# Row normalisation of a decoder's first body spread among its score masks, with another order of the first transfers

## What was changed

VectorE normalises pair 0 and pair 1 ahead of the first body, each as soon as its own rows are in, and pairs 2 and 3 among the four score masks of that body. In that body the first score mask stands ahead of both reciprocals, and the second reciprocal behind the second mask. The clearing of the padded v tile moves behind the statistics of pair 0. The loop over pairs is gone on VectorE and GpSimd. GpSimd computes the deviations of pairs 2 and 3 behind its work for the first body. The rows of pair 0 are the first transfer, then the constants and the weights of q, k and v with their biases; the rows of pair 1, some vectors, and the rows of pairs 2 and 3 follow. ScalarE waits for the zeroed rows in DRAM behind its score copies and not ahead of them. The first body alone has the new order of masks; all later bodies run as before.

```diff
--- before.py
+++ after.py
@@ -365,6 +365,7 @@
     qkv_w_in, wo_in, w1_in, w2_in = sem("qkv_w_in"), sem("wo_in"), sem("w1_in"), sem("w2_in")
     bvo_in, ln1_in, ln2_in = sem("bvo_in"), sem("ln1_in"), sem("ln2_in")
     dve_step, pool_step, act_step = sem("dve_step"), sem("pool_step"), sem("act_step")
+    first_step = sem("first_step")
     var_ready, rstd_ready = sem("var_ready"), sem("rstd_ready")
     h_ready, hbuf_ready, xb_ready = sem("h_ready"), sem("hbuf_ready"), sem("xb_ready")
     ht_done, ht_out = sem("ht_done"), sem("ht_out")
@@ -426,15 +427,36 @@
 
     @block.sync
     def _(sp):
-        sp.dma_start(const, t["consts"]).then_inc(const_in, 16)
-        for p in range(PAIRS):
+        def rows_in_pair(p):
             sp.dma_start(xst[:, TT * p:TT * p + TT, :],
                          t["x"][p * W:(p + 1) * W, :].rearrange("(t p) d -> p t d", p=P)).then_inc(x_in[p], 16)
-        def layer_weights(l, first):
+
+        def square(tile, name, l, done):
+            sp.dma_start(tile, t[name][l].rearrange("(k p) n -> p k n", p=P)).then_inc(done, 16)
+
+        def first_weights():
+
+            rows_in_pair(0)
+            sp.dma_start(const, t["consts"]).then_inc(const_in, 16)
+            square(wq, "L0_attn_Wq", 0, qkv_w_in)
+            sp.dma_start(qkb, t["qk_bias"][0]).then_inc(qkv_w_in, 16)
+            square(wk, "L0_attn_Wk", 0, qkv_w_in)
+            square(wv, "L0_attn_Wv", 0, qkv_w_in)
+            rows_in_pair(1)
+            sp.dma_start(vecs[:, V_BV:V_G1, :], t["rows"][0, V_BV:V_G1].partition_broadcast(P)).then_inc(bvo_in, 16)
+            rows_in_pair(2)
+            rows_in_pair(3)
+            square(wo, "L0_attn_Wo", 0, wo_in)
+            square(w1, "L0_attn_W1", 0, w1_in)
+            sp.dma_start(b1, t["b1_cols"][0]).then_inc(w1_in, 16)
+            sp.dma_start(vecs[:, V_G1:V_B2, :], t["rows"][0, V_G1:V_B2].partition_broadcast(P)).then_inc(ln1_in, 16)
+            sp.dma_start(w2, t["L0_attn_W2"][0].rearrange("(m p) n -> p m n", p=P)).then_inc(w2_in, 16)
+            sp.dma_start(vecs[:, V_B2:, :], t["rows"][0, V_B2:].partition_broadcast(P)).then_inc(ln2_in, 16)
+
+        def layer_weights(l):
 
             def after(sem, per_pair):
-                if not first:
-                    sp.wait_ge(sem, l * PAIRS * per_pair)
+                sp.wait_ge(sem, l * PAIRS * per_pair)
 
             after(v_done, 2)
             for tile, name in ((wq, "L0_attn_Wq"), (wk, "L0_attn_Wk"), (wv, "L0_attn_Wv")):
@@ -453,11 +475,10 @@
             sp.dma_start(b1, t["b1_cols"][l]).then_inc(w1_in, 16)
             after(down_done, 2)
             sp.dma_start(w2, t["L0_attn_W2"][l].rearrange("(m p) n -> p m n", p=P)).then_inc(w2_in, 16)
-            if not first:
-                sp.wait_ge(h_ready, 2 * PAIRS + 2 * l * PAIRS)
+            sp.wait_ge(h_ready, 2 * PAIRS + 2 * l * PAIRS)
             sp.dma_start(vecs[:, V_B2:, :], t["rows"][l, V_B2:].partition_broadcast(P)).then_inc(ln2_in, 16)
 
-        layer_weights(0, True)
+        first_weights()
 
         sp.wait_ge(zero_ready, 1)
         for q in range(4):
@@ -472,7 +493,7 @@
             sp.dma_start(dst, t[name]).then_inc(w_in_2, 16)
         sp.dma_start(rows2, t["rows2"].partition_broadcast(P)).then_inc(w_in_2, 16)
         with sp.Fori(1, L) as l:
-            layer_weights(l, False)
+            layer_weights(l)
 
         def context(p, first, more, done):
             sp.dma_start(first, t["ctxT"][0:P, ts(p, W)]).then_inc(done, 16)
@@ -556,15 +577,10 @@
         nc.gpsimd.memset(zero, 0.0).then_inc(zero_ready, 1)
         hold(pool, const_in, 16)
 
-        step.enter()
         deviations(1, 0, TT)
         pool.wait_ge(h_ready, 2)
         nc.gpsimd.tensor_copy(hbuf, hst[:, 0:TT, :]).then_inc(hbuf_ready, 1)
-        with pool.Fori(1, PAIRS) as p:
-            step.at(p)
-            deviations(p + 1, 0, TT)
-        step.at(PAIRS)
-        step.enter()
+        deviations(2, 0, TT)
 
         def layer(n, attn, ffn, end, after):
             m = n - 1
@@ -592,6 +608,10 @@
                 if ffn:
                     hold(pool, r1_ready, 2 * m + 2)
                 nc.gpsimd.tensor_tensor(xb, hst[:, ts(p, TT), :], row(V_BO, TT), ALU.add).then_inc(xb_ready, 1)
+            if not ffn:
+                for p in range(2, PAIRS):
+                    deviations(p + 1, 0, TT)
+                step.enter()
             if ffn:
                 more = 0
                 if end is not None:
@@ -726,11 +746,11 @@
                     act.wait_ge(sc_done, 4 * (BLOCKS * n + block) + g + 1)
                     nc.scalar.copy(scm[:, (4 * block + g) % SLOTS, :, :], pa[g][:, :].rearrange("p (h q) -> p h q", h=4)).then_inc(sco_ready, 1)
 
-            if not ffn:
-                act.wait_ge(zeroed, 16 * 4)
             if attn:
                 scores_copied(0)
                 scores_copied(1)
+                if not ffn:
+                    act.wait_ge(zeroed, 16 * 4)
                 if after is not None:
                     for k in range(KC):
                         input_evacuated(n + 1, k)
@@ -1028,37 +1048,30 @@
         step = Steps(dve, dve_step)
         v = nc.vector
 
-        def normalise(n, c, src, dst):
-
-            for i, one in enumerate(src):
-                last = v.bn_stats(out=stats[:, c + i, :], in_=one)
-            step.apart(last)
-            for i in range(len(src)):
-                last = v.bn_aggr(out=mv[:, c + i, :], in_=stats[:, c + i, :])
+        first = Steps(dve, first_step)
+
+        def first_statistics(p):
+            dve.wait_ge(x_in[p], 16)
+            for i in range(TT):
+                last = v.bn_stats(out=stats[:, i, :], in_=xst[:, p * TT + i, :])
+            first.apart(last)
+            for i in range(TT):
+                last = v.bn_aggr(out=mv[:, i, :], in_=stats[:, i, :])
             last.then_inc(var_ready, 1)
-            dve.wait_ge(rstd_ready, n)
-            for i, one in enumerate(src):
-                last = v.tensor_scalar(dst[i], one, mv[:, c + i, 0:1], rstd[:, c + i:c + i + 1], ALU.subtract, ALU.mult)
-            return last
-
+
+        def first_normalised(p):
+            dve.wait_ge(rstd_ready, p + 1)
+            for i in range(TT):
+                last = v.tensor_scalar(hst[:, p * TT + i, :], xst[:, p * TT + i, :], mv[:, i, 0:1], rstd[:, i:i + 1], ALU.subtract, ALU.mult)
+            last.then_inc(h_ready, 2)
+
+        first_statistics(0)
         step.after(v.memset(vpad, 0.0))
+        step.enter()
         dve.wait_ge(const_in, 16)
-        step.enter()
-
-        def first_rows(p):
-            step.at(p)
-            at = [bass.ds(p * TT + i, 1) for i in range(TT)]
-            normalise(p + 1, 0, [xst[:, j, :].rearrange("p a d -> p (a d)") for j in at],
-                      [hst[:, j, :].rearrange("p a d -> p (a d)") for j in at]).then_inc(h_ready, 2)
-
-        dve.wait_ge(x_in[0], 16)
-        first_rows(0)
-        for p in range(1, PAIRS):
-            dve.wait_ge(x_in[p], 16)
-        with dve.Fori(1, PAIRS) as p:
-            first_rows(p)
-        step.at(PAIRS)
-        step.enter()
+        first_normalised(0)
+        first_statistics(1)
+        first_normalised(1)
 
         def end_statistics(pair):
 
@@ -1158,9 +1171,14 @@
                                                po[s][:, ts(i, D)].rearrange("p (h e) -> p h e", h=H),
                                                vecs[:, V_BV, :].rearrange("p (h e) -> p h e", h=H), ALU.add)
                     last.then_inc(vaug_ready, 1)
+
+            def inverse(c):
+                dve.wait_ge(den_out, 2 * n + c + 1)
+                step.after(v.reciprocal(rden[:, c, :], rden[:, c, :]))
+
+            if attn and ffn:
                 for c in range(KC):
-                    dve.wait_ge(den_out, 2 * n + c + 1)
-                    step.after(v.reciprocal(rden[:, c, :], rden[:, c, :]))
+                    inverse(c)
 
             def mask_scores(tile):
                 block = 3 * (tile // 2) + 2 * (tile % 2)
@@ -1207,6 +1225,21 @@
                 return
             if end is not None:
                 end_statistics(end)
+            if attn and not ffn:
+                mask_scores(0)
+                inverse(0)
+                first_statistics(2)
+                mask_scores(1)
+                first_normalised(2)
+                inverse(1)
+                mask_scores(2)
+                first_statistics(3)
+                divide(0)
+                first_normalised(3)
+                mask_scores(3)
+                divide(1)
+                assert step.n == ATTN_STEPS
+                return
             if attn:
                 mask_scores(0)
             if end is not None:
```

## What the kernel has to compute

```python
def _ln(x, g, b):
    m = jnp.mean(x, axis=-1, keepdims=True)
    v = jnp.var(x, axis=-1, keepdims=True)
    return (x - m) * jax.lax.rsqrt(v + LN_EPS) * g + b

for l in range(L):                       # L = 4
    q = (x @ Wq[l] + bq[l]).reshape(B, S, H, HD)     # 16 heads of 16
    k = (x @ Wk[l] + bk[l]).reshape(B, S, H, HD)
    v = (x @ Wv[l] + bv[l]).reshape(B, S, H, HD)
    att = _causal_linear_attention(elu(q) + 1, elu(k) + 1, v)
    x = x + att.reshape(B, S, Dm) @ Wo[l] + bo[l]
    y = x = _ln(x, g1[l], be1[l])
    y = jax.nn.gelu(y @ W1[l] + b1[l], approximate=False) @ W2[l] + b2[l]
    x = _ln(x + y, g2[l], be2[l])
...
x = x + _L0_attn_ref(_layernorm(x, axis=-1), ...)
```

## Baseline

| What | Value |
|---|---|
| median of 3 runs | 2440.91 us |
| lowest and highest run | 2438.87 and 2442.47 us |
| span of the profiled execution | 2439.1 us |
| TensorE matmul busy | 2070.7 us, 85% |
| VectorE busy | 1749.3 us, 72% |
| ScalarE busy | 1053.5 us, 43% |
| GpSimd busy | 291.1 us, 12% |
| DMA | 102.79 MB, mean 42 GB/s |

### Its profile

One profiled execution on the slowest core, in us unless ns is written; L12 is line 12 of the kernel. 1 busy time (PEld: TensorE's weight loads), 2 busy tenths in 40 slices (PEclk: granted clock), 3 DMA queues, 4 the chain that ended last, 5 costly groups with the idle time before them and its releaser, 6 DMA issues. The chain is left out here.

```text
span 2439.1 us, 33598 instructions
## 1 busy us (share of the span) xinstructions
PE 2070.7 (85%) x12304; PEld 1268.9 (52%) x12304; DVE 1749.3 (72%) x2604; ACT 1053.5 (43%) x1646; POOL 291.1 (12%) x332
## 2 busy tenths in 40 slices
PE   4999999999999999884669778988798888669994
PEld 3666666666666666541224444444444445546662
DVE  6677777777777788769999989989899984210002
ACT  1222222222222222338666876576758842212220
POOL 1111111111111111100000000010010001310005
PEclk8999999999999999997869888978799996769997
DMA  6000000000000100011111110111101102103333
GB/s 235 2 1 18 27 26 1 18 27 26 1 18 27 31 1 1 1 56 41 52 41 36 42 52 24 37 41 35 35 24 54 52 18 78 44 20 108 108 116 112
DMA packets 57485, 102.79 MB, mean 42 GB/s; under 512 B 7828, under 2 KB 39087, under 8 KB 56832
## 3 DMA queue, kind: packets, MB, share of 16 engines
q1 hardware_dynamic: 54272, 93.67, 11.6%
q0 software_dynamic: 3072, 7.28, 1.0%
HBM read 87.10 MB, written 14.94 MB: 42 GB/s over the span
## 5 line engine op out<-in xcount | busy, mean ns | idle before, releaser
L1983 PE MATMUL pa<-arena 128*128 128x512 f32 x512 | 303.1, 722 | 93.4 <-DVE arena L1499 93.1
L1491 DVE TENSOR_TENSOR_SCAN arena<-arena 128x1024 f32<-128x1024 f32 x128 | 292.3, 2284 | 9.4 <-ACT arena L885 9.0
L1713 PE MATMUL po<-arena 128*128 128x256 f32 x960 | 224.2, 385 | 0.0
L1983 PEld LDWEIGHTS pa<-arena 128*128 128x128 f32 x512 | 102.7, 220 | 227.2 <-DVE arena L1499 125.8
L1703 PE MATMUL pa<-arena 128*128 128x512 f32 x480 | 212.4, 594 | 4.0 <-ACT arena L705 3.7
L553 POOL TENSOR_SCALAR arena<-arena 128x2 f32<-128x2 f32 (+1 forms) x92 | 27.7, 301 | 1513.9 <-DVE arena L1355 835.5
L1171 DVE TENSOR_TENSOR arena<-pa,arena 128x512 f32<-128x512 f32 x256 | 158.6, 681 | 67.3 <-PE pa L1661 67.2
L727 ACT COPY arena<-pa 128x512 f32<-128x512 f32 x128 | 65.7, 600 | 324.9 <-PE pa L1661 324.9
L869 ACT ACTIVATE arena<-arena 128x510 f32<-128x510 f32 x256 | 170.5, 717 | 59.4 <-DVE arena L1491 51.3
L1713 PEld LDWEIGHTS po<-arena 128*128 128x128 f32 x960 | 176.8, 189 | 32.8 <-issue 6.0
L1618 DVE TENSOR_TENSOR arena<-po,arena 128x512 f32<-128x512 f32 x16 | 11.1, 692 | 243.3 <-PE po L2252 217.5
(11 more groups left out here) (255 smaller groups left out, 3685.8 us busy)
## 6 DMA issues: line engine op xcount, KB each, us to landing
arena<-bc_rows SPq DMA_DIRECT2D x64, 512.0 KB, 4.4
arena<-in_L_ffn_W SPq DMA_DIRECT2D x16, 1024.0 KB, 7.3
arena<-in_L_attn_W SPq DMA_DIRECT2D x8, 1024.0 KB, 5.5
rows_to_experts<-arena SPq DMA_DIRECT2D x4, 1024.0 KB, 12.7
arena<-rows_to_experts SPq DMA_DIRECT2D x8, 512.0 KB, 8.8
rows_from_experts<-arena SPq DMA_DIRECT2D x8, 512.0 KB, 3.3
arena<-in_x SPq DMA_DIRECT2D x4, 512.0 KB, 7.6
arena<-in_rows SPq DMA_DIRECT2D x8, 256.0 KB, 3.1
```

What stands on the lines that cost most here:

```text
L1491: v.tensor_tensor_scan(h.rearrange(flat), decay.rearrange(flat), h.rearrange(flat), 0.0, ALU.mult, ALU.add).then_inc(scan_done, 1)
L1713: last = mm(po[s][:, ts(i, D)], gT[:, c, ts(tile, P)], w2[:, c, :], start=c == 0, stop=c == FM - 1)
L1983: last = mm(pa[c][:, :], ident, uh[i % len(uh)][:, n, :], start=g == 0 and n == 0, stop=g == NS // NG - 1 and n == NG - 1)
```

## On the chip

Change in run time: -0.34%.

The changed kernel takes 2432.49 us in the median (2425.72 to 2442.21, 15 runs), beside 2443.76 us (2438.87 to 2446.43, 15 runs) of the kernel before in the same comparison. The recorded ratio is 0.9966, with a 95% interval of 0.9955 to 0.9977: 8.3 us less, 5.6 to 11.0 by the interval. The profiled execution has a span of 2430.6 us, 8.5 less than that of before.

What follows compares the result with a forecast made beforehand. VectorE was taken to bound the first 73 us: 13.4 us sooner at the features, 2.4 given back, leaving 11, and 2 more among the masks; about 12 us should reach the end, giving 2429 us, range 2424 to 2436.

Steps and rivals of the forecast that it cites:

- The rows of pair 0 sooner by 1.4 us: Front: the rows of pair 0, now transferred first, land about 1.4 us sooner than 5.90, when their statistics began.
- The first product at 16.7, the features 13.4 us sooner: Front: with pairs 2 and 3 gone, the first product is ready near 16.7, so features begin 13.4 us earlier.
- The features paced by TensorE, 2.4 us given back: Features: TensorE's 9.06 us of products replace a shorter VectorE stretch and give back 2.4 us, leaving 11 us.
- The reciprocals and the late rows hidden among the masks, 2 us more gained: First body's masks: two reciprocals (6.74 us) and two normalisations (8 us) go into VectorE's gaps, gaining 2 us more.
- the prediction's own way to the other side: First body onward: TensorE idle between masks falls to low clock, late normalisations delay masks, later bodies lose the rest: 2446 us.
- All of it reaches the end: After the first body's last division: work unchanged, TensorE paces later bodies, so about 12 us should reach the end.

## Looking back

### Why the prediction was right in direction and size, and too large in all steps but one

**The main cause.** The gain comes from the normalisation of pairs 2 and 3 leaving the stretch ahead of the first product. With that part alone undone, the last division of the first body started at 69.47 us in place of 61.15 (before: 72.11), and the whole kernel took 1.0002 of the time before (0.9992 to 1.0012), where the full change took 0.9966 (0.9955 to 0.9977). In the front VectorE was alone on the way: TensorE had finished the products of q and k at 24.0 us and VectorE first read one at 30.09. Among the masks the same work stands in time in which VectorE had waited for scores: that wait fell from 8.7 to 2.1 us. Of the 8.3 us, 2.7 are a collision with GpSimd that comes back with the two pairs (below). The other parts are small: with the old order of transfers the products started 0.29 us later, and the new order of masks is worth 0.3 to 0.4 us.

**The rows of pair 0 sooner by 1.4 us: missed.** They were in at 5.15 in place of 5.90, and the products started at 14.59 in place of 14.95. Half of the 0.75 us was lost since the clearing of the v tile (1.76 us) had moved from idle time ahead of the rows to a place between statistics and normalisation, where it outlasted GpSimd's deviation by 0.4 us.

**The first product at 16.7, the features 13.4 us sooner: 18.14, and 11.95 sooner.** The sum by the rows is: 12.66 us between the end of pair 1 and the end of pair 3 are gone, pair 1 ends 1.77 us sooner (15.55 and 17.32; it no longer waits for the rows of pairs 2 and 3), and VectorE now waits 2.51 us for the product. TensorE started that product only 0.36 us sooner and took 3.5 us for it. That is the low clock by the pace (its first loads of weights came 0.85 us apart, the later ones 0.43), though the profile's clock column shows 1.00 there. The end of the front in the kernel before shows that 2.6 us of the 12.66 were no work of pair 3 but a collision:

```profile
25.99 3.99 DVE L1041 TENSOR_SCALAR arena<-arena  x4 [1.80 <-POOL arena L554]
26.80 2.39 POOL L594 TENSOR_TENSOR arena<-arena 128x1024 f32<-128x1024 f32 x1
```

Of the four normalising instructions, which take 0.40 us each elsewhere, the first took 0.99 us beside GpSimd's copy of 128x1024 (25.80 to 26.84) and the second 2.43 beside GpSimd's addition of the output bias. With that addition moved later in the kernel before, the four took 1.96 us in place of 3.99, and the addition then lengthened VectorE's scans from 2.44 to 4.54 us, so that nothing was gained in sum. In the changed kernel it runs from 16.81 to 19.17, mostly while VectorE waits for TensorE, and the reading of the product at 18.14, beside it, took 0.75 us as the next one did. The Trainium skill, "SBUF — State Buffer", section "Who interferes with whom", says that VectorE and GpSimd share one pair of ports as an exclusive lock: a VectorE instruction in a two-port mode, as tensor_scalar can have, and GpSimd's instruction wait for one another whole, and a VectorE instruction with two inputs in SBUF contends with a GpSimd instruction that reads SBUF. Both measured lengthenings by the addition (2.03 and 2.10 us, the second on a scan with two inputs in SBUF) agree with it and are not far from the length of GpSimd's instruction.

**The features paced by TensorE, 2.4 us given back: right, and less, 1.65.** They took 7.28 us (18.14 to 23.89 + 1.53) in place of 5.63, which leaves a lead of 10.3 at the scans; 11 was forecast. What the forecast left out is that this pace now varies: the sixteen matmuls of the products took 8.59 us in the traced execution and 8.90 in another one of the same program. In the kernel before VectorE came so late that their length (9.06 us, and 8.52 in the execution with the addition moved) did not matter.

**The reciprocals and the late rows hidden among the masks, 2 us more gained: missed, 0.66.** From the end of the bias of v to the last division the kernel before took 30.0 us and the changed one 29.35, with two pairs' normalisation inside. In the kernel before the bias of v ends at 42.10 us, and these are its first and third mask:

```profile
49.02 2.48 DVE L1171 TENSOR_TENSOR arena<-pa,arena 128x512 f32<-128x512 f32 x4
...
60.79 2.48 DVE L1171 TENSOR_TENSOR arena<-pa,arena 128x512 f32<-128x512 f32 x4 [1.19 <-PE pa L1661]
```

| stretch of VectorE, us | before | changed | both reciprocals first |
|---|---|---|---|
| end of the bias of v to the first mask | 6.92 | 0.51 | 6.69 |
| first to second mask | 8.10 | 8.04 | 8.03 |
| second to third mask | 3.67 | 7.07 | 3.69 |
| third mask to last division | 11.32 | 13.73 | 11.32 |
| sum | 30.01 | 29.35 | 29.73 |

The hiding of the row work was right: with both reciprocals ahead of the first mask, as in the kernel before, and all the row work among the masks, no stretch got longer. The extra 2 us failed in the second reciprocal. The first one (3.34 us) went into the gap behind the first mask, where TensorE takes 3.86 and 3.53 us for two blocks of scores at its low clock, and the statistics of pair 2 filled that gap up. The second one stands where the kernel before had a wait of 1.19 us, and pushed the third mask 3.4 us back. TensorE, idle for 2.28 us by it, then fell to its low clock (0.54 from 52.0 to 55.4 us), so that the two weighings that divide the first half took 3.46 us in place of 1.97, and the last stretch 2.4 us more; with both reciprocals first, where it was not idle there, the clock was 1.00 from 52.0 to 55.4 us. That is, in small, the prediction's own way to the other side: a TensorE left idle between the masks. Against the order with both reciprocals first, the new order of masks is worth 0.3 to 0.4 us (29.73 beside 29.35 and 29.47), and not 2.

**All of it reaches the end: missed by 2.7 us in one comparison and by 5.1 in another.** The lead of 10.5 to 11 us at the end of the first body became 8.3 us of time in one comparison (5.6 to 11.0) and 5.4 in another (2.2 to 8.5). One mechanism is shown: in the state-space stage TensorE falls to its low clock at places that differ between executions of one program. In one trace of the changed kernel VectorE waited 2.4 and 0.9 us for it there, in another not at all, and the lead near 2137 us was 8.1 and 10.9. The Trainium skill, "TensorE: Matmul & The Clock Gate", Part 1, says that the moment at which the clock changes differs from run to run since it does not start with the kernel; the products of the first body agree, 8.59 and 8.90 us in two executions. The gain in time (by the ratio) was below the lead in each kernel with new code. The last two columns are from one trace each: the lead at ScalarE's table load near 1813 us, and the time from there to its table load near 2137 us, which was 320.04 us in the kernel before:

| kernel | lead at the end of the first body, us | gain in time, us (interval) | lead near 1813 us | 1813 to 2137 us |
|---|---|---|---|---|
| changed | 10.96 | 8.3 (5.6 to 11.0) | 11.72 | 323.64 |
| changed, second comparison | 10.51 | 5.4 (2.2 to 8.5) | 11.03 | 320.17 |
| both reciprocals first | 9.91 | 6.6 (3.7 to 9.3) | 10.28 | 320.17 |
| old order of transfers | 8.33 | 5.9 (3.2 to 8.8) | 9.45 | 326.93 |
| pairs 2 and 3 in front | 2.64 | -0.5 (-2.9 to 2.0) | 7.32 | 326.71 |
| started 14.4 us later | -6.49 | -7.3 (-10.7 to -4.1) | -9.03 | 323.63 |

So the traces say where a lead is lost. In five of the six it was still whole near 1813 us, and the stage behind that took about 320.2, 323.6 or 326.8 us, at a mean granted clock of 0.83, 0.82 and 0.80 to 0.81. The changed program itself had both 323.6 and 320.2, and at 320.2 it is as fast there as the kernel before, and its second trace ended 11.3 us ahead (spans of 2427.8 and 2439.1 us). So no loss that it must have behind its first body is seen. What stays open is the mean: both traces with the old front (the second with the addition moved) had 320.0 and 320.2, and whether the executions of the kernel before fall into the longer lengths as often as those of the changed one, two traces cannot say. The lead at the first body is a single reading too. The traced execution had the shortest products of all traces with the new front, and the traced execution of the kernel before got its rows of pair 1 0.53 us later than another one with the same front; both make 10.96 a lead on the high side.

In sum the first body forecast 13 us and gave 10.96: 1.45 short at the first product, 0.75 better in what TensorE gave back, 1.3 short among the masks. Of the forecast 12 us in time 8.3 arrived. The forecast of 2429 us was kept within its range by its width of 7 us on the slow side, and in part by luck: the median was 2432.49 us in one comparison and 2436.83, above the range's end of 2436, in the other.

### What to carry to other kernels

Look for work at the front that only later stages need, and for an engine that idles among its consumers in the first stage, and move the one into the other. Expect less than the length of what was moved: here 12.66 us left the front, undoing that part alone lost 8.3 us, and VectorE now waits 2.51 us for TensorE, which became the next limit. Count a gap only where a wait stands in the rows: a second piece put where there was only a 1.2 us wait came back as delay, and TensorE's clock fell behind it. Where one instruction in a row of equal ones is many times longer than the others, see what GpSimd does at that moment before counting it as work.

### What the runs showed of the hardware

- TensorE's clock made more of the differences in the first body than the transfers did. With products starting at 14.56, 14.59, 14.60, 14.88 and 28.96 us, behind the same transposes, the same sixteen matmuls took 9.29, 8.59, 8.90, 9.63 and 10.06 us. The denominators behind the same 2.56 us of idle time took 1.99 us in three traces (granted clock 1.00) and 3.49 and 3.68 in two (0.56 and 0.54).
- GpSimd's addition on 128x1024 (2.4 to 2.7 us) held a VectorE tensor_scalar of 0.40 us for 2.43 us, and lengthened four scans by 2.10 us, all of it in the second of them (2.77 us in place of 0.67). A tensor_scalar that read PSUM beside it took its usual 0.75 us.
- The stage from 1813 to 2137 us, with the same work in every kernel here, took 320.0 to 320.2, 323.6 or 326.7 to 326.9 us in eight traces, at a mean granted clock of 0.83, 0.82 and 0.80 to 0.81.
- Executions of the changed kernel spread over 16.5 us, beside 7.6 us for the kernel before in the same comparison; the shortest had a higher mean granted clock than the longest (0.918 at 2425.72 us, 0.911 at 2442.21).
